# A graph network on one core: both dense layers, the second table's rows and the unpacking of the edges go block by block through the first pass

**Trace summary.** How to read it: one execution, slowest core, us unless ns; L and a number is a source line. 1 busy time by engine, 2 the same in 40 slices (tenths; PEclk the granted TensorE clock), 3 DMA queues, 4 the chain that set the end, 5 groups by cost and what they waited for, 6 DMA issues and landing times.

```text
span 5318.3 us, 64872 instructions
## 1 busy us (share of the span) xinstructions
PE 3969.3 (75%) x19468; PEld 2668.9 (50%) x19468; DVE 2844.8 (53%) x10165; ACT 1348.0 (25%) x5769; POOL 3385.6 (64%) x3530
## 2 busy tenths in 40 slices
PE   6677777777777777778667777777777777778559
PEld 5533333333333333336445665555555565656448
DVE  8944445444454444447864444444444444445931
ACT  0055555555555555554200000000000000001212
POOL 0077777777777777771047777777777777774141
PEclk9977787777787777778889999999999999999879
DMA  4133333333333333331045555555555555553130
GB/s 105 51 105 106 106 106 106 106 107 106 107 107 106 107 106 106 107 106 36 0 132 133 131 132 132 132 131 132 132 131 132 132 132 132 133 131 96 39 111 21
DMA packets 263396, 567.72 MB, mean 107 GB/s; under 512 B 84810, under 2 KB 150439, under 8 KB 263086
## 3 DMA queue, kind: packets, MB, share of 16 engines
q0 software_dynamic: 168224, 466.63, 34.6%
q1 hardware_dynamic: 89438, 95.24, 5.8%
q10 hardware_dynamic: 5424, 2.10, 0.2%
HBM read 533.61 MB, written 30.12 MB: 106 GB/s over the span
## 4 chain that ended last, share of the span: by engine, by line
POOL 41%; issue 17%; PE 16%; DMA 16%; DVE 9%; DVEq 1%; ACT 0%; POOLq 0%; SPq 0%; ACTq 0%
POOL work L574 40%; DMA work<-t_d,srci 15%; PE psE L702 7%; PE psY L685 2%; DVE work L1164 2%; PE psY L659 1%; PE psY L898 1%; DVE work L1240 1%; PE psE L891 1%; PE psY L782 1%; PE psT L685 1%; DVE both L1108 1%; POOL accf L625 0%; PE psE L685 0%; DMA work<-in_dst 0%
## 5 line engine op out<-in xcount | busy, mean ns | idle before, releaser
L574 POOL DMA_INDIRECT work<-t_d,srci x3430 | 3278.2, 956 | 1583.8 <-issue 950.9
L702 PE MATMUL psE<-work,both 128*128 128x257 f32 x6860 | 2494.6, 478 | 1032.8 <-DMA work<-t_d,srci 522.2
L702 PEld LDWEIGHTS psE<-work,both 128*128 128x128 f32 x6860 | 1291.1, 221 | 1944.8 <-DMA work<-t_d,srci 1204.9
L967 ACT ACTIVATE work<-work 128x35 f16<-128x35 bf16 x5145 | 1127.3, 310 | 1043.2 <-DVE work L1293 1043.2
L1293 DVE TENSOR_SCALAR work<-iob,work 128x35 bf16<-128x35 bf16 x1715 | 278.0, 257 | 1091.1 <-PE psY L723 1072.7
L1221 DVE TENSOR_SCALAR both<-iof,dstf 128x128 f32<-128x128 f32 x3430 | 758.7, 307 | 19.6 <-PE psE L702 18.4
L950 ACT COPY accf<-psE 128x257 f32<-128x257 f32 x98 | 35.7, 364 | 2180.6 <-PE psE L702 2180.6
L1240 DVE TENSOR_TENSOR work<-work,psT 128x514 f32<-128x514 f32 x286 | 197.9, 692 | 376.4 <-DMA work<-t_d,srci 352.0
L1240 DVE TENSOR_TENSOR work<-work,psE 128x514 f32<-128x514 f32 (+1 forms) x286 | 197.5, 691 | 362.5 <-DMA work<-t_d,srci 349.9
L1240 DVE TENSOR_TENSOR work<-work,psY 128x514 f32<-128x514 f32 x286 | 197.8, 692 | 349.5 <-DMA work<-t_d,srci 332.4
L685 PE MATMUL psT<-relb,work 125*128 125x257 bf16 x2262 | 311.5, 282 | 21.5 <-DVE work L1229 21.5
(11 more groups left out here) (253 smaller groups left out, 2219.0 us busy)
## 6 DMA issues: line engine op xcount, KB each, us to landing
work<-t_d,srci POOLq DMA_INDIRECT x3430, 2.8
work<-types_d SPq DMA_DIRECT2D x245, 218.8 KB
t_d<-accf SPq DMA_DIRECT2D x14, 910.0 KB, 6.2
h_d<-accf SPq DMA_DIRECT2D x1, 6370.0 KB, 20.8
X<-in_x SPq DMA_DIRECT2D x1, 6144.0 KB
out<-X SPq DMA_DIRECT2D x6, 896.0 KB
work<-in_L_ffn_w SPq DMA_DIRECT2D x2, 1024.0 KB, 6.4
dstf<-in_dst SPq DMA_DIRECT2D x49, 17.5 KB, 1.7
```

Of the source, the lines that this page charges most:

```text
L574: pool.indirect_dma_start(gath[:, n % RG, :], None, table, bass.IndirectOffsetOnAxis(ap=srci[:, n:n + 1], axis=0)).then_inc(s_g[n % RG], 16)
L702: ins = nc.tensor.matmul(psE[:, b % 2, 0:DW], sel[:, third, k % SG, :], gath[:, n % RG, 0:DW], start=(k == 0), stop=(k == C - 1))
L967: ins = nc.scalar.activation(to_s3[:, n % 2, i, j, :], to_s[:, n % 2, i, :], ACT.Copy, scale=load3[:, b // RB % 2, j, w:w + 1])
```

**Starting point.**

| what | before |
| --- | --- |
| median of 3 runs | 5313.63 us (5313.4 to 5313.65) |
| profiled execution | 5320.06 us, span 5318.3 us |
| busy PE / DVE / ACT / POOL | 3969.3 / 2844.8 / 1348.0 / 3385.6 us |
| gathers of both passes | 3430, mean 956 ns |
| chain that ended last | POOL 41%, issue 17%, PE 16%, DMA 16%, DVE 9% |

**Computes.**

```python
# x: 6250 nodes x 256; src, dst: 206,250 edges, sorted by dst; types: 0 to 499
def layer0(feat):                       # feat = layernorm(x)
    t1 = feat @ W1
    msg = (t1[src] + (feat[src] * feat[dst]) @ W2) / (sqrt(deg[src]) * sqrt(deg[dst]))[:, None]
    embed = where(in_cnt > 0, t1 + segment_sum(msg, dst), 0) + b
    embed = leaky_relu(embed, 0.01)
    return embed / max(norm(embed), 1e-12)
x = x + layer0(layernorm(x))
x = x + layernorm(x) @ weight.T + bias          # the first feed-forward layer
x = x + relational_layer(layernorm(x), src, dst, types)   # gathers rows by src again, x relation of the type
x = x + topk_ffn(layernorm(x))
```

**Patch.** The last sums of a block stay in PSUM, and short stages carry each block on, each some steps of seven slots behind the gathers: `features`, `embeddings`, `residual`, `ffn_input`, `fed`, `table_row` on VectorE with their parts on TensorE and ScalarE. Each row block of `t2_d` is stored when it is ready, and the edges are unpacked and their types stored in groups of three blocks. The path for edges out of order runs ahead of each pass into `acc_d`, which is cleared in DRAM first; each block's sum begins with a matmul of the identity and the block's rows of `acc_d`, in both passes. The two sweeps `dense(0)` and `dense(1)` with their vector and scalar parts, `in_place()` over all slots, the transposes of the types and `table(1)` are removed.

```diff
 # SyncE
+            def load_old(layer, b):
+                if b >= 1:
+                    sp.wait_ge(s_mm, summed(layer * SLOTS + C * (b - 1) + MM))
+                sp.dma_start(old[:, :], acc_d[P * b:P * b + P, :]).then_inc(s_old, 16)
+            def store_row(b):
+                sp.wait_ge(s_row, b + 1)
+                sp.dma_start(t2_d[P * b:P * b + P, :], row[:, b % 2, :]).then_inc(s_rowd[b % 2], 16)
...
+            table()
+            sp.wait_ge(s_zerod, 16)
             unordered(0)
+            sp.wait_ge(s_td, 16 * (NB // 7))
+            load_old(0, 0)
+            for b in range(NB + 2):
+                if b + 1 < NB:
+                    load_old(0, b + 1)
+                if RB <= b < NB and b % RB == 0:
+                    store_types(b // RB - 1)
+                if b >= 2:
+                    store_row(b - 2)
+            store_types(RANKS - 1)
...
+            unordered(1)
+            load_old(1, 0)
             load_types(0)
             load_types(1)
-            table(1, t2_d)
             for n in range(2, NB * SPB):
+                if n % SPB == SPB - 1 and n // SPB + 1 < NB:
+                    load_old(1, n // SPB + 1)
                 load_types(n)
 # GpSimd
+            unordered(0, t1_d)
             gathers(0, t1_d)
-            unordered(0, t1_d)
             pool.wait_ge(s_idx, 1)
-            pool.wait_ge(s_td, 2 * 16 * (NB // 7))
+            pool.wait_ge(s_rowd[0], 16 * -(-NB // 2))
+            pool.wait_ge(s_rowd[1], 16 * (NB // 2))
+            unordered(1, t2_d)
             gathers(1, t2_d)
 # TensorE
             def aggregate(layer, n):
-                if k == 0 and b >= 2:
-                    pe.wait_ge(s_ev, layer * NB + b - 1)
+                if k == 0:
+                    if b >= 2:
+                        pe.wait_ge(s_feat if layer == 0 else s_ev, b - 1)
+                    pe.wait_ge(s_old, 16 * (layer * NB + b + 1))
+                    nc.tensor.matmul(psE[:, b % 2, 0:DW], ident[:, :], old[:, 0:DW], start=True, stop=False)
...
             def first_pass():
                 rank(0)
-                for n in range(NB * SPB + 1):
+                for n in range(NB * SPB + SPB + 6):
...
+                    for m in due(n, 10):       # block m when n = 5 m + 10
+                        feed_forward(m)
+                    for m in due(n, 9):
+                        turn_ffn(m)
+                    for m in due(n, 6):
+                        messages(m)
+                    for m in due(n, 5):
+                        turn_features(m)
+                    for r in due3(n, 4):
+                        turn_types(r)
+            def turn_features(b):
+                pe.wait_ge(s_feat, b + 1)
...
+                for t in range(4):
+                    ins = nc.tensor.transpose(psE[:, 2, t * P:t * P + P], feat[:, t * P:t * P + P], ident[:, :])
+                ins.then_inc(s_feat_tp, 1)
+            def messages(b):
+                pe.wait_ge(s_feat_t, b + 1)
...
+                for t in range(4):
+                    ins = nc.tensor.matmul(psE[:, 3, 0:D], feat_t[:, t * P:t * P + P], (w1s if t < 2 else w2s)[:, t % 2, :],
+                                           start=(t == 0), stop=(t == 3))
+                ins.then_inc(s_msg, 1)
 # ScalarE
+            act.wait_ge(s_zero, 1)
+            act.dma_start(acc_d.rearrange("(b p) w -> p b w", p=P),
+                          zero.unsqueeze(1).broadcast_to([P, NB, W])).then_inc(s_zerod, 16)
             first_pass()
...
+            def embed_norm(b):
+                act.wait_ge(s_embed, b + 1)
+                nc.scalar.activation(embed[:, 0, :], embed[:, 1, :], ACT.Square,
+                                     accum_out=ssq[:, b:b + 1]).then_inc(s_norm, 1)
+                act.wait_ge(s_norm, 2 * b + 1)
+                nc.scalar.activation(ssq[:, b:b + 1], ssq[:, b:b + 1], ACT.Sqrt).then_inc(s_norm, 1)
+            def deviation1(b):
+                act.wait_ge(s_var1, b + 1)
+                nc.scalar.activation(rstd[:, b:b + 1], rstd[:, b:b + 1], ACT.Sqrt).then_inc(s_std1, 1)
 # VectorE, at the end of each step n of the first pass
+                    for m in due(n, 12):
+                        table_row(m)
+                    for m in due(n, 11):
+                        fed(m)
+                    for m in due(n, 9):
+                        ffn_input(m)
+                    for m in due(n, 8):
+                        residual(m)
+                    for m in due(n, 7):
+                        embeddings(m)
+                    for m in due(n, 5):
+                        features(m)
+                    for r in due3(n, 3):
+                        in_place(r)
+            def features(b):
+                link(v.tensor_scalar(xhat, X[:, b, :], mean[:, b:b + 1], rstd[:, b:b + 1], ALU.subtract, ALU.mult))
+                dve.wait_ge(s_mm, summed(C * b + C))
...
+                v.scalar_tensor_tensor(feat[:, 0:D], psE[:, b % 2, 0:D], degu[:, b:b + 1], xhat, ALU.mult, ALU.add)
+                v.scalar_tensor_tensor(feat[:, D:2 * D], psE[:, b % 2, 0:D], degu[:, b:b + 1], xhat,
+                                       ALU.mult, ALU.mult).then_inc(s_feat, 1)
...
+            def residual(b):
+                dve.wait_ge(s_norm, 2 * b + 2)
+                link(v.tensor_scalar(ssq[:, b:b + 1], ssq[:, b:b + 1], 1e-12, None, ALU.max))
+                link(v.reciprocal(ssq[:, b:b + 1], ssq[:, b:b + 1]))
+                link(v.scalar_tensor_tensor(X[:, b, :], embed[:, 1, :], ssq[:, b:b + 1], X[:, b, :], ALU.mult, ALU.add))
+                spread(b, 0).then_inc(s_var1, 1)       # bn_stats, bn_aggr, + epsilon
...
+            def table_row(b):
+                dve.wait_ge(s_std2, b + 1)
...
+                v.tensor_scalar(row[:, b % 2, 0:D], X[:, b, :], mean[:, b:b + 1], rdeg[:, b:b + 1],
+                                ALU.subtract, ALU.mult).then_inc(s_row, 1)
```

More of the change, by code:

```diff
@@ L186, in program @@
         assert o + (NB * 3 * C + 1) // 2 <= 11604
-        o = 5 * W
-        word = work[:, o:o + SLOTS].bitcast(I32)
-        o += SLOTS
[L192 to L195, removed]
+        o = 0
+        feat = accf[:, o:o + 2 * D]
+        o += 2 * D
+        feat_t = accf[:, o:o + 2 * D]
+        o += 2 * D
+        xhat = accf[:, o:o + D]
+        o += D
+        embed = accf[:, o:o + 2 * D].rearrange("p (r d) -> p r d", r=2)
+        o += 2 * D
+        ffn = accf[:, o:o + D]
+        o += D
+        ffn_t = accf[:, o:o + D]
+        o += D
+        row = accf[:, o:o + 2 * W].rearrange("p (r w) -> p r w", r=2)
+        o += 2 * W
+        typf = accf[:, o:o + SLOTS]
+        o += SLOTS
+        word = accf[:, o:o + RW].bitcast(I32)
+        o += RW
+        types_h = accf[:, o:o + P].bitcast(F16).rearrange("p (r e) -> p r e", r=2)
+        o += P
+        early = accf[:, o:o + 3 * NB].rearrange("p (b c) -> p b c", c=3)
+        old = both[:, 3 * SG * P:3 * SG * P + W]
+        zero = work[:, 11604 - W:11604]
         u_rows, u_rel, u_old = gath[0:NP, 0, :], gath[0:NP, 1, :], gath[0:NP, 2, :]
@@ L352, in program @@
         s_sqd = sem("s_sqd")
-        s_typd = sem("s_typd")
+        s_typd = [sem(f"s_typd{k}") for k in range(2)]
         s_oht = sem("s_oht")
@@ L363, in program @@
         s_idx = sem("s_idx")
+        s_zero = sem("s_zero")
+        s_zerod = sem("s_zerod")
+        s_old = sem("s_old")
+        s_feat = sem("s_feat")
+        s_feat_tp = sem("s_feat_tp")
+        s_feat_t = sem("s_feat_t")
+        s_msg = sem("s_msg")
+        s_embed = sem("s_embed")
+        s_norm = sem("s_norm")
+        s_var1 = sem("s_var1")
+        s_std1 = sem("s_std1")
+        s_ffn = sem("s_ffn")
+        s_ffn_tp = sem("s_ffn_tp")
+        s_ffn_t = sem("s_ffn_t")
+        s_fed = sem("s_fed")
+        s_var2 = sem("s_var2")
+        s_std2 = sem("s_std2")
+        s_row = sem("s_row")
+        s_rowd = [sem(f"s_rowd{k}") for k in range(2)]
+        s_typf = sem("s_typf")
+        s_typ_tp = sem("s_typ_tp")
+        s_typ_h = sem("s_typ_h")
         s_trow = sem("s_trow")
@@ L452, in slots_of, with due, due3 @@
             return 2 * q, min(2, SLOTS - 2 * q)
+        def due(n, j):
+            b = (n - j) // SPB
+            return [b] if n >= j and (n - j) % SPB == 0 and b < NB else []
+        def due3(n, j):
+            return [r for r in range(RANKS) if n == SPB * (RB * r + blocks_of(r)) + j]
         def blocks_of(r):
@@ L482, in _, with table, store_types @@
                                      a[bass.ds(first, WIN)].rearrange("(p k) -> p k", k=C)).then_inc(done, 16)
-            def table(layer, dram):
+            def table():
                 for c in range(NB // 7):
-                    sp.wait_ge(s_trow, layer * NB + 7 * (c + 1))
-                    sp.dma_start(dram.rearrange("(b p) w -> p b w", p=P)[:, 7 * c:7 * c + 7, :],
+                    sp.wait_ge(s_trow, 7 * (c + 1))
+                    sp.dma_start(t1_d.rearrange("(b p) w -> p b w", p=P)[:, 7 * c:7 * c + 7, :],
```

(216 more changed lines are left out.)

188 lines of the change are left out of this document (55 added, 133 removed).

**Predicted.** The prediction took GpSimd's gather issue to bound the first pass, and work in series the gap between passes. Its terms: 5313.6 - 252 + 25 (8, 12 and 5) = 5087 us, range 5,050 to 5,130.

**After the run.** Faster: a run takes 4.4% less time than it did.

| what | before | after |
| --- | --- | --- |
| median | 5313.51 us (5312.85 to 5313.65) | 5076.55 us (5074.25 to 5080.23, 4 runs) |
| ratio to before | 1 | 0.9555 (95% interval 0.9538 to 0.9571) |
| span of the profiled execution | 5318.3 us | 5072.5 us |
| start of the first gather, first pass | 266.29 us | 280.28 us |
| start of the last gather, first pass | 2426.55 us | 2439.29 us |

The two spans differ by 245.8 us and the medians by 237.0 us, because the profiled execution of before took 5320.06 us, 6.5 us more than its median, and that of after 5074.25 us, 2.3 us less. The starts in the table and the ends of the two spans divide the 245.8 us: the first gather +14.0, the first pass from its first to its last gather -1.3, the way from there to the second pass -255.8, and all behind it -2.7.

A forecast was written before the change was run, and what follows sets the result against it.

The forecast's parts named there:

- The gap of 282 us between the passes: Between the passes: unpacking, two dense layers and the second table's rows leave this stretch; about 30 us stay, gain 252 us.
- The gathers stay the limit of the first pass: First pass: GpSimd's gathers, some 44 us a block of 35, still set the time; VectorE then works some 29 us.
- the ring hides delays, +12 us: First pass: 18 slots hide delays of some microseconds; ScalarE, VectorE or TensorE still delay the ring a little, 12 us.
- waits for TensorE's sums: First pass before the change: 40 of 1,830 us of GpSimd's time read as waits; idle time almost all issue, 403 us.
- The moved work: First pass: each block gets an estimated 7 us more on VectorE, 6 on TensorE and 2 on ScalarE.
- The staggered steps keep the waits short: First pass: steps are staggered so that most waits find their producer done; no size of its own.
- the other side's mechanism: First pass: in-order waits stop TensorE, emptying the ring; 6 us a block over 49 blocks, about 5,360 us; slower: 0.04.
- Clearing the accumulator competes with the first table's store, +8 us: Before the first pass: clearing the accumulator in DRAM competes with the first table's store and costs 8 us.
- The identity matmuls in the second pass, +5 us: Second pass: the extra identity matmuls cost 5 us.
- the two charges on the passes: 12 us in the first pass for ring delays and 5 us in the second for identity matmuls.

**Why the prediction was right.**

The prediction was 5,087 us (5,050 to 5,130), faster; 5,076.55 us were measured. The main cause is the one it named: the dense layers, the unpacking and the second table's rows left the stretch in which nothing was gathered, which shrank from 282.3 to 26.5 us, and run beside the gathers, which set the time of the first pass with this work in it (2,159.0 us) as without it (2,160.3 us).

1. *The gap of 282 us between the passes shrinks to about 30 us, gain 252 us.* Right: from the start of the last gather to the start of the next pass's first gather it went from 282.3 to 26.5 us, 255.8 us less. (The prediction read both ends of the gap one gather off: the last gather landed at about 2,429.3 us and the next started at 2,708.8, which is 279.5 us from landing to start; its 282 us are the length from start to start.) What is left is the last block's chain and its store.

2. *The gathers stay the limit of the first pass, the ring hides delays, +12 us.* Right in kind, the term was too large: from first to last gather the pass took 2,160.3 us before and 2,159.0 after, so it cost nothing. A gather lasts 0.955 us in both. The 40 us in 1,830 us that the prediction read as waits for TensorE's sums are pauses of 0.3 us like those put down to issue, in both kernels: GpSimd never waited for a free buffer. The moved work was near its estimate on VectorE (5.9 us a block, 7 forecast) and ScalarE (1.5, 2 forecast); TensorE was busy only 0.3 us a block more (6 forecast), since its matmuls of the sums took 194 us less in that stretch. How much room there is was measured by leaving the gathers out: the other engines' work then took 28.7 us a block after the change, against 44.1 us that 35 gathers take. With that edit on both kernels the change saves only 82 us from the first gather of the first pass to the first of the second; with the gathers it saves 257 us. So 175 us of the gain exist because GpSimd's issue leaves the other engines idle, and 82 us come without it. How many of the 15 us a block of room can still be used beside running gathers was not settled, since the vector operations that were added to test it slowed the gathers themselves (four in each step cost the kernel 88 us).

3. *The staggered steps keep the waits short; if they didn't, the ring would run empty in each block.* This was the other side's mechanism, put at 6 us a block and 5,360 us. With all stages of a block in one step it shows: in the first pass GpSimd waited 47 times for sums, up to 6.5 us, where it had not waited at all, and the kernel took 5,224.5 us, 148 us or 3.0 us a block more. Even then it was faster than before the change. So the overlap gives most of the gain, and the stagger guards 148 us of it.

4. *Clearing the accumulator competes with the first table's store, +8 us.* Right cause, too small: the first gather starts 14.0 us later. With the clearing issued some 200 us earlier it starts at 266.0 us, as before the change, and the kernel takes 5,063.0 us, 13.6 us less (some 10 us by the ratios to the kernel before, which was measured with each). The size was off: beside the clearing the pieces of the table's store landed in 14.1 us, without it in 5.8.

5. *The identity matmuls in the second pass, +5 us.* They cost nothing that can be seen: from the first gather of the second pass to the end it is 2,609.5 us before and 2,606.8 after. GpSimd's issue holds that pass too: a gather starts every 1.26 us there, before and after, and no pause before one is longer than 0.3 us.

In the profiled execution the terms together gained 245.8 us where the forecast had 227: 17 us were charged to the two passes, which paid nothing and gained 4, the gap gave 4 us more, and the start took 6 us more. By the medians the gain is 237 us, and the forecast was 10 us high. That the start was charged 6 us too little is hidden behind the two charges on the passes, which did not fall due; that these offset each other was luck.

**What to carry to other kernels.**

Where one engine issues gathers at a fixed pace, look at what the other engines do per block in that stage and at what stands alone between stages; work that fits beside the pace costs nothing, here 247 us of VectorE and 60 us of ScalarE in 1,830 us for no time at all. Take it through in steps that are late enough for each producer to be done (with all stages of a block in one step, 148 us came back), and move one-time transfers away from the store that the stage waits for. Before vector work is put beside gathers of GpSimd, see in the timeline whether a gather grows when it runs beside that form of operation: the size alone doesn't tell.

**What the runs showed of the hardware.**

Four tensor_scalar operations of 128x256 f32 with constant scalars, 0.89 us together, made the gather that GpSimd issued beside them last 1.48 us instead of 0.95; one such group in each of the 244 steps cost 88 us of the kernel, and ten operations a step cost 342 us. Operations of the same size with scalars by partition (0.41 us each), or that read PSUM (0.48 us), left the gathers beside them at 0.95 to 0.96 us in the mean in the kernel after. The Trainium skill, "SBUF — State Buffer", section "Who interferes with whom", says that VectorE in a mode that uses both ports contends with GpSimd for a port pair that they share, that whichever issues first holds the pair for the whole instruction, and it counts tensor_scalar among the operations that can enter such a mode. The traces agree for the form with constants, which took 0.22 us each in a row where the form with scalars by partition took 0.32; that it is this lock was not tested by itself.

The mean granted clock of TensorE in the first pass, a mix of its levels of 1.2 and 2.4 GHz, rose from 0.77 to 0.85 with the added work (570 to 2400 us), and its matmuls of the sums shortened from 547 to 482 ns. The pass was as long as before, since TensorE is not its limit.
